# The second LayerNorm of a pre-norm layer, applied on VectorE instead of ScalarE

## The chip, the cores and the metric

The kernel runs on 8 cores of one Trainium2 chip, and each core computes one of the 8 sequences; no core talks to another. The metric is the time on the device in microseconds (us) of the slowest core. TensorE is called PE in the profile, VectorE DVE, ScalarE ACT, GpSimd POOL and SyncE SP.

## The reference

One transformer layer, x of shape (8, 4096, 1024) in f32. Cut to what matters:

```python
x = x + attention(layernorm(x), Wq, Wk, Wv)      # one head of width 1024, causal
x = x + moe(layernorm(x), w1, b1, w2, b2, centroids, w_route)

def layernorm(x, eps=1e-5):
    m, v = mean(x, -1), var(x, -1)
    return (x - m) / sqrt(v + eps)

def moe(x, ...):                                 # 8 experts of 512, the best 2 by the gate
    logits = cosine(x, centroids) + x @ w_route.T
    gates  = softmax of the two largest logits of a token, 0 elsewhere
    h      = gelu(x @ w1[e] + b1[e])             # for every expert e
    return sum_e gates[e] * (h @ w2[e] + b2[e])
```

## The kernel before

A core has 4096 tokens, in 32 tiles of 128. Tokens lie on the partitions where sums over the 1024 features are taken. The kernel has three phases, one after the other.

Phase A1 (up to about 499 us) normalises x, transposes it on PE, and computes Q, K and V. K and V stay in SBUF (the tensor arena), Q goes to DRAM (qt_scr).

Phase A2 (about 499 to 1201 us) is the one that the change touches. It goes over 8 groups g2 of 4 token tiles. For each group:

- SP loads the group's Q (qbuf, L524). The load for group g2 + 1 stands in SP's queue right behind the x tiles of group g2.
- The score burst: for each of 4 g2 + 4 key tiles j, PE computes scores for the 512 queries into one of two PSUM buffers (psc, L538), and ACT takes the exp (probsT, L551). From the third key tile on PE waits for an exp to free its buffer. DVE masks the four diagonal tiles (L559).
- Then for each of the group's four tiles t: PE multiplies the probabilities with V, 3 (t + 1) matmuls into pctx (L588, L590, L593), a PSUM tile with a single buffer, so the next tile's matmuls wait until DVE has read it. DVE takes the reciprocal of the row sum (L607), forms x2b = context / sum + x (L611), sums it and its squares (L614, L615), and computes the variance in small steps (L619 to L626). ACT takes its power of -0.5 by Ln and Exp (L632, L635), DVE computes the offset -mean * rstd (L641), and ACT applies the LayerNorm: ln2 = x2b * rstd + offset, in bf16 (L660). Three more small DVE steps (L643 to L651) and two on ACT (L664, L668) give the token's inverse norm for the cosine.
- Tail A of the tile before (t - 1): PE transposes its ln2 (L429), DVE copies it from PSUM to ln2Ts (L441), POOL's queue stores it to DRAM (L450) and behind it x2b (L452), for phase C. ACT and DVE work on two buffers of x2b, ln2 and ln2Ts.
- Tail B of the tile before that (t - 2): PE computes the routing logits from ln2Ts (L464), DVE copies them (L474) and forms the top two (L477 to L484), ACT takes an exp (expl, L491), DVE makes the gates (L496 to L509).

Each engine runs its instructions in the order of the program. On DVE a tile's sequence is thus L607 to L651 of tile t, L441 of t - 1, L474 to L509 of t - 2. What keeps the buffers apart is a set of waits, of which one matters most here: L607 of tile t waits until the x2 store of tile t - 2 has landed (L603), since L611 writes the same buffer. That store is issued behind L441 of tile t - 2, which DVE runs behind the statistics of tile t - 1. On ACT the exps of the next group's score burst stand behind the LayerNorm, L664, L668 and the expl (L491) of the group's last tile.

Behind the last tile POOL's queue loads w1 (L684) and then w2 (L698) into the arena. Phase C (from about 1201 us) computes the experts in 16 groups of 256 tokens; its first matmuls (L828) wait for w1.

The waits in front of a tile's work on DVE and the LayerNorm on ACT:

```python
v.wait_ge(sPe.h, ctx_done[t])                       # L600
v.wait_ge(sXr[t % 2].h, xr_ld[t])                   # L601
v.wait_ge(sSl[t % 2].h, x2_store[t - 2])            # L603, t >= 2
v.wait_ge(sAc.h, ln2_done[t - 2])                   # L604, t >= 2
v.wait_ge(sAc.h, V["rstd2_%d" % (t - 1)])           # L606, t >= 1
```

Of the kernel before, what the change touches and what calls it, by code (L numbers as in the profile page):

```python
# [20 lines left out]
AF = mybir.ActivationFunctionType  # L21
ALU = mybir.AluOpType
# [17 lines left out]
def build(debug_taps=False):  # L40
# [24 lines left out]
    V = {}  # L65

    with ExitStack() as topctx:
# [10 lines left out]
        stt = E(nc.sbuf_tensor("stt", [128, 20], F32))  # L78
# [21 lines left out]
        sPe = Ctr("sPe")  # L100
        sAc = Ctr("sAc")
        sVe = Ctr("sVe")
# [293 lines left out]
        with ExitStack() as pa2:  # L396
# [4 lines left out]
            x2b = Ea(nc.sbuf_tensor("x2b", [128, 2, D], F32))  # L401
            ln2 = Ea(nc.sbuf_tensor("ln2", [128, 2, D], BF16))
# [12 lines left out]
            ln2_done = [None] * NT  # L415
            ln2T_tr = [None] * NT
# [5 lines left out]

            def emit_a2_tailA(t):
                def a2_pe_tr(pe, t=t):
                    pe.wait_ge(sAc.h, ln2_done[t])
                    if t >= 1:
                        pe.wait_ge(sVe.h, ln2T_cp[t - 1])
                    for kd in range(KD):
                        mm = pe.transpose(ptrA[:, kd * 128:(kd + 1) * 128],  # L429
                                          ln2[:, t % 2, kd * 128:(kd + 1) * 128],  # L430
                                          ident[:])
                    ln2T_tr[t] = sPe.inc(mm)
                blk.tensor(a2_pe_tr)

                def a2_ve3_t(v, t=t):
                    v.wait_ge(sPe.h, ln2T_tr[t])
                    if t >= 2:
                        v.wait_ge(sSl[t % 2].h, x2_store[t - 2])
                        v.wait_ge(sPe.h, rt_done[t - 2])
                    ln2T_cp[t] = sVe.inc(  # L440
                        v.tensor_copy(ln2Ts[:, t % 2, :], ptrA[:]))  # L441
                blk.vector(a2_ve3_t)

                def a2_gp_t(gp, t=t):
                    gc, sub = t // 2, t % 2
                    gp.wait_ge(sVe.h, ln2T_cp[t])
                    dst = ln2t_scr[gc].rearrange("p (kd tc) -> p kd tc", kd=KD)[
                        :, :, sub * 128:sub * 128 + 128]
                    src = ln2Ts[:, t % 2, :].rearrange("p (kd c) -> p kd c", kd=KD)
                    spill_done[t] = sSl[t % 2].inc(gp.dma_start(out=dst, in_=src), 16)  # L450
                    gp.wait_ge(sVe.h, V["st2_%d" % t])
                    x2_store[t] = sSl[t % 2].inc(gp.dma_start(  # L452
                        out=x2_scr[gc, :, sub * 1024:sub * 1024 + 1024],
                        in_=x2b[:, t % 2, :]), 16)
                blk.gpsimd(a2_gp_t)
# [57 lines left out]
            for g2 in range(8):  # L513
# [51 lines left out]
                for tl in range(4):  # L565
                    t = 4 * g2 + tl
# [32 lines left out]
                    def a2_ve_t(v, t=t):  # L599
                        v.wait_ge(sPe.h, ctx_done[t])  # L600
                        v.wait_ge(sXr[t % 2].h, xr_ld[t])  # L601
                        if t >= 2:
                            v.wait_ge(sSl[t % 2].h, x2_store[t - 2])  # L603
                            v.wait_ge(sAc.h, ln2_done[t - 2])  # L604
                        if t >= 1:
                            v.wait_ge(sAc.h, V["rstd2_%d" % (t - 1)])  # L606
                        w = sVe.inc(v.reciprocal(stt[:, 15:16], pctx[:, 1024:1025]))  # L607
                        v.wait_ge(sVe.h, w)
                        x2t = x2b[:, t % 2, :]
                        ctx_ev[t] = sVe.inc(  # L610
                            v.scalar_tensor_tensor(x2t, pctx[:, 0:1024], stt[:, 15:16],  # L611
                                                   xr[:, t % 2, :], ALU.mult, ALU.add))
                        v.wait_ge(sVe.h, ctx_ev[t])
                        v.reduce_sum(stt[:, 0:1], x2t, AX.X)  # L614
                        w = sVe.inc(v.scalar_tensor_tensor(  # L615
                            xr[:, t % 2, :], x2t, 1.0, x2t, ALU.bypass, ALU.mult,
                            accum_out=stt[:, 1:2]))
                        v.wait_ge(sVe.h, w)
                        w = sVe.inc(v.tensor_scalar(stt[:, 2:3], stt[:, 0:1],  # L619
                                                    1.0 / 1024.0, None, ALU.mult))  # L620
                        v.wait_ge(sVe.h, w)
                        w = sVe.inc(v.tensor_scalar(stt[:, 7:8], stt[:, 2:3],
                                                    stt[:, 2:3], -EPS, ALU.mult, ALU.add))
                        v.wait_ge(sVe.h, w)
                        V["st2_%d" % t] = sVe.inc(
                            v.tensor_scalar(stt[:, 3:4], stt[:, 1:2], 1.0 / 1024.0,  # L626
                                            stt[:, 7:8], ALU.mult, ALU.subtract))
                    blk.vector(a2_ve_t)

                    def a2_ac_t(s, t=t):  # L630
# [6 lines left out]

                    def a2_ve2_t(v, t=t):
                        v.wait_ge(sAc.h, V["rstd2_%d" % t])
                        V["negmr2_%d" % t] = sVe.inc(  # L640
                            v.tensor_scalar(stt[:, 6:7], stt[:, 2:3], -1.0,  # L641
                                            stt[:, 5:6], ALU.mult, ALU.mult))
                        w = sVe.inc(v.tensor_scalar(stt[:, 8:9], stt[:, 3:4], -EPS,  # L643
                                                    stt[:, 5:6], ALU.add, ALU.mult))
                        v.wait_ge(sVe.h, w)
                        w = sVe.inc(v.tensor_scalar(stt[:, 9:10], stt[:, 8:9],
                                                    stt[:, 5:6], 1024.0,
                                                    ALU.mult, ALU.mult))
                        v.wait_ge(sVe.h, w)
                        V["t4_%d" % t] = sVe.inc(  # L650
                            v.tensor_scalar(stt[:, 9:10], stt[:, 9:10], 1.0, 1e-24,  # L651
                                            ALU.mult, ALU.add))
                    blk.vector(a2_ve2_t)

                    def a2_ac2_t(s, t=t):
                        s.wait_ge(sVe.h, V["negmr2_%d" % t])
                        if t >= 2:
                            s.wait_ge(sPe.h, ln2T_tr[t - 2])
                        ln2_done[t] = sAc.inc(
                            s.activation(ln2[:, t % 2, :], x2b[:, t % 2, :],  # L660
                                         AF.Identity,
                                         bias=stt[:, 6:7], scale=stt[:, 5:6]))
                        s.wait_ge(sVe.h, V["t4_%d" % t])
                        w = sAc.inc(s.activation(stt[:, 10:11], stt[:, 9:10], AF.Ln))  # L664
                        s.wait_ge(sAc.h, w)
                        rc = 16 + (t % 4)
                        V["rr_%d" % t] = sAc.inc(
                            s.activation(stt[:, rc:rc + 1], stt[:, 10:11], AF.Exp,  # L668
                                         scale=-0.5))
                    blk.scalar(a2_ac2_t)  # L670

                    if t >= 1:
# [49 lines left out]
        with ExitStack() as pc:  # L722
# [40 lines left out]
            for gc in range(16):  # L763
# [97 lines left out]
                for tl in range(2):  # L861
                    t = 2 * gc + tl
# [91 lines left out]
```

## Time and profile before

| What | Value |
|---|---|
| Time, median of 2 runs | 2377.39 us (2368.22 and 2386.56) |
| The profiled execution | 2368.03 us |
| Its span on core 3, the slowest | 2366.5 us (other cores from 2354.0) |
| Busy in the span | PE 1938.5 us (82%), DVE 603.3 (25%), ACT 576.2 (24%), POOL 86.2 (4%) |
| Mean granted clock of PE | 0.906 of full speed on core 3 |
| Window 499 to 1201 us (A2) | PE 552.8 us busy, DVE 240.8, ACT 153.4 |
| L660, LayerNorm on ACT | 32 times, 39.7 us |

The span runs from the first to the last instruction of a core; 1.5 us of the profiled execution lie outside it. A line number is that of the kernel before. "Idle before" is the time in which an engine had nothing to run before an instruction, and the name behind the arrow is what ended it, inferred from the semaphores. PE's busy time includes matmuls at a lowered clock.

### The profile page before, as it was taken

Reading aid. Unit: us, or ns where it says so; the run is one execution under the profiler, and the core shown is the slowest. Engines: PE = TensorE matmul, PEld = TensorE weight load, DVE = VectorE, ACT = ScalarE, POOL = GpSimd, SP = SyncE. Lnnn points to the kernel's source line nnn. Section 1 sums busy time; section 2 is a strip of 40 time slices with the busy share of each in tenths; the row PEclk is TensorE's granted clock in tenths of the full one; section 3 lists DMA queues with packets and bytes.
Section 4 is the critical chain, followed back from the end, with each engine's and each line's share of the span. In section 5 each row is a group of like instructions: output and inputs, shape, how many; then the busy total and the mean of one; then the engine's idle time right before and its main releaser. Section 6 shows DMA issues by size and latency. Waiting matters only on the chain.

```text
span 2366.5 us, 32930 instructions; the slowest of 8 cores (2354.0 to 2366.5 us)
## 1 busy us (share of the span) xinstructions
PE 1938.5 (82%) x12448; PEld 1142.0 (48%) x12448; DVE 603.3 (25%) x1654; ACT 576.2 (24%) x1236; POOL 86.2 (4%) x129
## 2 busy tenths in 40 slices
PE   3888888955677888999934699999999999999988
PEld 2666556722333434443423255555555565555554
DVE  2233222134335223140321122222122212222211
ACT  2333343312221221313111022222111222222111
POOL 0000000000000000000010000000000000000000
PEclk9999999977888999999967799999999999999999
DMA  8211221022223122020179401111111001111100
GB/s 157 69 54 56 61 63 55 28 107 86 67 85 107 36 73 84 24 86 23 55 155 168 90 15 40 36 45 45 45 45 45 28 28 45 36 45 45 45 19 19
DMA packets 41164, 142.81 MB, mean 60 GB/s; under 512 B 4114, under 2 KB 4114, under 8 KB 37938
## 3 DMA queue, kind: packets, MB, share of 16 engines
q0 software_dynamic: 25552, 73.42, 12.4%
q1 hardware_dynamic: 15458, 67.28, 9.1%
q8 instruction: 103, 1.69, 0.3%
q14 instruction: 51, 0.42, 0.1%
HBM read 113.44 MB, written 50.33 MB: 69 GB/s over the span
## 4 chain that ended last, share of the span: by engine, by line
PE 68%; DVE 12%; DMA 7%; issue 5%; ACT 3%; another core or an unknown queue 2%; POOL 1%; DVEq 1%; ACTq 0%; SPq 0%; POOLq 0%
PE ph L828 20%; PE psc L538 10%; PE pout L874 10%; PE pout L876 9%; PE pqk L358 9%; PE pctx L588 3%; DMA x_scr<-x2b 3%; PE pctx L590 3%; DMA wqkv<-wvT 2%; DVE x2b L611 2%; DMA arena<-w1s 2%; DVE gbc L811 1%; PE pbc L802 1%; DVE stt L248 1%
## 5 line engine op out<-in xcount | busy, mean ns | idle before, releaser
L828 PE MATMUL ph<-ln2Tg,arena 128*128 128x256 bf16 x4096 | 490.9, 285 | 31.1 <-DMA arena<-w1s 31.1
L846 ACT ACTIVATE hT<-ph,b_s 128x256 bf16<-128x256 f32 x512 | 242.7, 474 | 880.1 <-PE ph L828 880.1
L828 PEld LDWEIGHTS ph<-ln2Tg,arena 128*128 128x128 bf16 x4096 | 387.7, 102 | 136.4 <-issue 38.4
L874 PE MATMUL pout<-arena,hT 128*128 128x512 bf16 x1024 | 389.7, 381 | 59.0 <-DMA b_s<-b 40.7
L876 PE MATMUL pout<-arena,hT 128*128 128x512 bf16 x1024 | 389.4, 380 | 0.0
L538 PE MATMUL psc<-qbuf,arena 128*128 128x512 bf16 x1152 | 272.1, 401 | 60.6 <-ACT probsT L551 52.8
L358 PE MATMUL pqk<-xlnT,wqkv 128*128 128x256 bf16 x2048 | 260.6, 294 | 72.4 <-ACT qstage L376 60.0
L358 PEld LDWEIGHTS pqk<-xlnT,wqkv 128*128 128x128 bf16 x2048 | 214.6, 105 | 119.2 <-issue 77.1
L588 PE MATMUL pctx<-arena,probsT 128*128 128x512 bf16 x528 | 210.3, 398 | 72.8 <-DVE x2b L611 72.7
L855 DVE TENSOR_TENSOR hT<-hT,gbc 128x256 bf16<-128x256 bf16 x512 | 149.6, 292 | 374.0 <-ACT hT L846 374.0
L538 PEld LDWEIGHTS psc<-qbuf,arena 128*128 128x128 bf16 x1152 | 116.5, 102 | 212.9 <-issue 92.5
L590 PE MATMUL pctx<-arena,probsT 128*128 128x512 bf16 x528 | 212.4, 402 | 0.0
L874 PEld LDWEIGHTS pout<-arena,hT 128*128 128x128 bf16 x1024 | 100.4, 98 | 187.9 <-issue 71.5
L893 DVE TENSOR_TENSOR outsb<-pout,x2g 128x1024 f32<-128x1024 f32 x32 | 39.2, 1225 | 493.9 <-PE pout L882 295.1
L876 PEld LDWEIGHTS pout<-arena,hT 128*128 128x128 bf16 x1024 | 100.4, 98 | 117.9 <-issue 1.6
L551 ACT ACTIVATE probsT<-psc 128x512 bf16<-128x512 f32 x144 | 85.1, 596 | 178.0 <-PE psc L538 178.0
L588 PEld LDWEIGHTS pctx<-arena,probsT 128*128 128x128 bf16 x528 | 53.4, 101 | 142.4 <-issue 88.1
L319 PE MATMUL pv<-wqkv,xlnT 128*128 128x512 bf16 x512 | 113.1, 379 | 1.2 <-DMA wqkv<-wvT 1.2
L802 PE MATMUL pbc<-gT,sel_s 8*128 8x256 bf16 x128 | 32.8, 348 | 75.5 <-DVE gbc L811 45.6
L305 DVE COPY xlnT<-ptr 128x1024 bf16<-128x1024 bf16 x32 | 20.7, 686 | 283.7 <-PE ptr L295 283.7
L593 PE MATMUL pctx<-arena,probsT 128*128 128x1 bf16 x528 | 89.5, 169 | 0.0
L632 ACT ACTIVATE stt<-stt 128x1 f32<-128x1 f32 x32 | 6.5, 203 | 336.7 <-DVE stt L626 336.7
(88 smaller groups left out, 1046.8 us busy)
## 6 DMA issues: line engine op xcount, KB each, us to landing
xbuf<-x SPq DMA_DIRECT2D x32, 512.0 KB, 3.5
xr<-x SPq DMA_DIRECT2D x32, 512.0 KB, 3.7
x_scr<-x2b POOLq DMA_DIRECT2D x32, 512.0 KB, 3.8
x2g<-x_scr SPq DMA_DIRECT2D x16, 1024.0 KB, 7.5
out<-outsb POOLq DMA_DIRECT2D x32, 512.0 KB, 2.9
qt_scr<-qstage POOLq DMA_DIRECT2D x16, 512.0 KB, 3.8
qbuf<-qt_scr SPq DMA_DIRECT2D x8, 1024.0 KB, 6.3
ln2t_scr<-ln2Ts POOLq DMA_DIRECT2D x32, 256.0 KB, 3.2
```

The lines of the kernel that those rows point to most:

```text
L319: mm = pe.matmul(pv[tl][:, half * 512:(half + 1) * 512], xlnT[:, g % 2, kd, tl * 128:(tl + 1) * 128], wqkv[:, 2, kd, half * 512:(half + 1) ...
L358: mm = pe.matmul(pqk[u % 2][:, 0:256], wqkv[:, proj, kd, m * 128:(m + 1) * 128], xlnT[:, g % 2, kd, :], start=(kd == 0), stop=(kd == KD - 1))
L538: mm = pe.matmul(psc[j % 2][:], arena[:, kd * 4096 + j * 128:kd * 4096 + j * 128 + 128], qbuf[:, g2 % 2, kd, :], start=(kd == 0), stop=(kd ...
L551: s.activation(probsT[:, j, :], psc[j % 2][:], AF.Exp, scale=1.0 / 32.0))
L588: pe.matmul(pctx[:, 0:512], lhs, arena[:, base:base + 512], start=st, stop=sp)
L590: pe.matmul(pctx[:, 512:1024], lhs, arena[:, base + 512:base + 1024], start=st, stop=sp)
L593: mm = pe.matmul(pctx[:, 1024:1025], lhs, arena[:, ONESCOL:ONESCOL + 1], start=st, stop=sp)
L828: mm = pe.matmul(ph[hc % 2][:, 0:256], arena[:, kd * 4096 + hc * 128: kd * 4096 + hc * 128 + 128], ln2Tg[:, gc % 2, kd, :], start=(kd == 0 ...
L846: s.activation(hT[:, hc, :], ph[hc % 2][:, 0:256], AF.Gelu, bias=b1s[:, hc:hc + 1]))
L855: V["gm_%d_%d" % (gc, hc)] = sVe.inc(v.tensor_tensor(hT[:, hc, :], hT[:, hc, :], gbc[:, e, :], ALU.mult))
L874: pe.matmul(pout[tl][:, 0:512], lhs, arena[:, b:b + 512], start=(hc == 0), stop=False)
L876: pe.matmul(pout[tl][:, 512:1024], lhs, arena[:, b + 512:b + 1024], start=(hc == 0), stop=False)
```

## The change

The LayerNorm of x2b moves from ACT (one activation with a scale and an offset per token) to DVE (one tensor_scalar, multiply and add with the same two columns). On DVE it stands behind the offset, between what were L641 and L643, with a wait for the offset and, from tile 2 on, for the transposes of tile t - 2. PE's transposes now wait for DVE's counter instead of ACT's. DVE's wait for ln2_done of tile t - 2 is dropped, since the work is its own. Nothing else differs: buffers, DMAs and PE's order are the same.

```diff
--- before.py
+++ after.py
@@ -422,7 +422,7 @@
 
             def emit_a2_tailA(t):
                 def a2_pe_tr(pe, t=t):
-                    pe.wait_ge(sAc.h, ln2_done[t])
+                    pe.wait_ge(sVe.h, ln2_done[t])
                     if t >= 1:
                         pe.wait_ge(sVe.h, ln2T_cp[t - 1])
                     for kd in range(KD):
@@ -601,7 +601,6 @@
                         v.wait_ge(sXr[t % 2].h, xr_ld[t])
                         if t >= 2:
                             v.wait_ge(sSl[t % 2].h, x2_store[t - 2])
-                            v.wait_ge(sAc.h, ln2_done[t - 2])
                         if t >= 1:
                             v.wait_ge(sAc.h, V["rstd2_%d" % (t - 1)])
                         w = sVe.inc(v.reciprocal(stt[:, 15:16], pctx[:, 1024:1025]))
@@ -637,9 +636,17 @@
 
                     def a2_ve2_t(v, t=t):
                         v.wait_ge(sAc.h, V["rstd2_%d" % t])
-                        V["negmr2_%d" % t] = sVe.inc(
+                        w = sVe.inc(
                             v.tensor_scalar(stt[:, 6:7], stt[:, 2:3], -1.0,
                                             stt[:, 5:6], ALU.mult, ALU.mult))
+                        V["negmr2_%d" % t] = w
+                        v.wait_ge(sVe.h, w)
+                        if t >= 2:
+                            v.wait_ge(sPe.h, ln2T_tr[t - 2])
+                        ln2_done[t] = sVe.inc(
+                            v.tensor_scalar(ln2[:, t % 2, :], x2b[:, t % 2, :],
+                                            stt[:, 5:6], stt[:, 6:7],
+                                            ALU.mult, ALU.add))
                         w = sVe.inc(v.tensor_scalar(stt[:, 8:9], stt[:, 3:4], -EPS,
                                                     stt[:, 5:6], ALU.add, ALU.mult))
                         v.wait_ge(sVe.h, w)
@@ -653,13 +660,6 @@
                     blk.vector(a2_ve2_t)
 
                     def a2_ac2_t(s, t=t):
-                        s.wait_ge(sVe.h, V["negmr2_%d" % t])
-                        if t >= 2:
-                            s.wait_ge(sPe.h, ln2T_tr[t - 2])
-                        ln2_done[t] = sAc.inc(
-                            s.activation(ln2[:, t % 2, :], x2b[:, t % 2, :],
-                                         AF.Identity,
-                                         bias=stt[:, 6:7], scale=stt[:, 5:6]))
                         s.wait_ge(sVe.h, V["t4_%d" % t])
                         w = sAc.inc(s.activation(stt[:, 10:11], stt[:, 9:10], AF.Ln))
                         s.wait_ge(sAc.h, w)
```

DVE's queue in the middle of A2, one tile, from the offset to the routing scalars of two tiles before, in the kernel before (stt is the tensor of per-token scalars, sPe, sAc, sVe and sSl are the counters of PE, ACT, DVE and the stores):

```order
L641 TENSOR_SCALAR stt<-stt 128x1 [waits sAc]
L643 TENSOR_SCALAR stt<-stt 128x1
L646 TENSOR_SCALAR stt<-stt 128x1 [waits sVe]
L651 TENSOR_SCALAR stt<-stt 128x1 [waits sVe]
L442 UNCONDITIONAL_BRANCH
L441 COPY ln2Ts<-ptrA 128x1024 [waits sPe,sSl1]
L486 UNCONDITIONAL_BRANCH
L474 COPY rt<-prt 128x16 [waits sPe,sAc]
L477 SCALAR_TENSOR_TENSOR logit<-rt,stt 128x8 [waits sVe]
L481 MAX top<-logit 128x8 [waits sVe]
L484 TENSOR_SCALAR stt<-top 128x1 [waits sVe]
```

The same place on DVE in the changed kernel, whose lines have moved by a few (L640 is the offset, L647 the LayerNorm, L650 to L658 the three steps for the norm; ln is the tensor ln2):

```order
L640 TENSOR_SCALAR stt<-stt 128x1 [waits sAc]
L647 TENSOR_SCALAR ln<-x2b,stt 128x1024 [waits sVe,sPe]
L650 TENSOR_SCALAR stt<-stt 128x1
L653 TENSOR_SCALAR stt<-stt 128x1 [waits sVe]
L658 TENSOR_SCALAR stt<-stt 128x1 [waits sVe]
L442 UNCONDITIONAL_BRANCH
L441 COPY ln2Ts<-ptrA 128x1024 [waits sPe,sSl0]
L486 UNCONDITIONAL_BRANCH
L474 COPY rt<-prt 128x16 [waits sPe,sAc]
L477 SCALAR_TENSOR_TENSOR logit<-rt,stt 128x8 [waits sVe]
L481 MAX top<-logit 128x8 [waits sVe]
L484 TENSOR_SCALAR stt<-top 128x1 [waits sVe]
```

The LayerNorm has come in between the offset and the three small steps, in front of L441 and L474.

ACT's queue around the end of a tile and the expl of two tiles before, in the kernel before:

```order
L632 ACTIVATE stt<-stt 128x1 [waits sVe]
L635 ACTIVATE stt<-stt 128x1 [waits sAc]
L670 UNCONDITIONAL_BRANCH
L660 ACTIVATE ln<-x2b,stt 128x1024 [waits sVe,sPe]
L664 ACTIVATE stt<-stt 128x1 [waits sVe]
L668 ACTIVATE stt<-stt 128x1 [waits sAc]
L492 UNCONDITIONAL_BRANCH
L491 ACTIVATE expl<-logit,stt 128x8 [waits sVe]
```

The same place on ACT in the changed kernel:

```order
L635 UNCONDITIONAL_BRANCH
L631 ACTIVATE stt<-stt 128x1 [waits sVe]
L634 ACTIVATE stt<-stt 128x1 [waits sAc]
L670 UNCONDITIONAL_BRANCH
L664 ACTIVATE stt<-stt 128x1 [waits sVe]
L668 ACTIVATE stt<-stt 128x1 [waits sAc]
L492 UNCONDITIONAL_BRANCH
L491 ACTIVATE expl<-logit,stt 128x8 [waits sVe]
```

The activation L660 with its two waits is gone; the two small activations behind it stay where they were.

## Rows read from the trace of the kernel before

**Rows 1.** The page, part 4: the chain that ended last, by engine.
```profile
PE 68%; DVE 12%; DMA 7%; issue 5%; ACT 3%; another core or an unknown queue 2%; POOL 1%; DVEq 1%; ACTq 0%; SPq 0%; POOLq 0%
```

**Rows 2.** Waits in A2: engine line <- releaser: us, times, longest us.
```profile
DVE stt L607 <- PE pctx L593: 81.1, 13, 12.6
PE pctx L588 <- DVE x2b L611: 72.7, 23, 7.9
PE psc L538 <- ACT probsT L551: 52.8, 7, 10.6
DVE stt L607 <- DMA x_scr<-x2b: 51.7, 15, 6.6
...
DVE stt L607 <- PE prt L464: 7.4, 2, 4.8
```

**Rows 3.** Chain in order of time, tiles 8-9: start us, us, what.
```profile
632.42 1.29 DVE x2b L611
...
638.76 0.70 DVE ln2Ts L441
...
640.77 3.83 DMA x_scr<-x2b
645.10 1.29 DVE x2b L611
```

**Rows 4.** Timeline, tile 3: start, us, engine, line, operation, [idle before].
```profile
538.12 0.21 DVE L641 TENSOR_SCALAR stt<-stt 128x1 f32<-128x1 f32 x1 [0.69 <-ACT stt L635]
538.25 0.20 DVE L643 TENSOR_SCALAR stt<-stt 128x1 f32<-128x1 f32 x1
538.49 1.24 ACT L660 ACTIVATE ln<-x2b,stt 128x1024 bf16<-128x1024 f32 x1 [0.47 <-DVE stt L643]
538.56 0.21 DVE L646 TENSOR_SCALAR stt<-stt 128x1 f32<-128x1 f32 x1
...
539.12 0.69 DVE L441 COPY ln2Ts<-ptrA 128x1024 bf16<-128x1024 bf16 x1
...
539.73 0.16 DVE L474 COPY rt<-prt 128x16 f32<-128x16 f32 x1
...
541.06 1.06 ACT L551 ACTIVATE probsT<-psc 128x512 bf16<-128x512 f32 x2
...
541.78 0.58 PE L538 MATMUL psc<-qbuf,arena 128*128 128x512 bf16 x1 [8.64 <-ACT probsT L551]
```

**Rows 5.** Groups of instructions: L614, L162, and L474 in A2.
```profile
L614 DVE TENSOR_REDUCE stt<-x2b 128x1 f32<-128x1024 f32 x32 | 39.0, 1220 | 3.3
...
L162 DVE TENSOR_SCALAR cnormbf<-centf,cstat 8x1024 bf16<-8x1024 f32 x1 | 0.7, 740 | 0.7 <-ACT cstat L157 0.7
...
L474 DVE COPY rt<-prt 128x16 f32<-128x16 f32 x31 | 5.1, 164 | 0.0
```

**Rows 6.** Chain in order of time, tile 31, DVE's queue.
```profile
1188.67 0.02 DVEq L603
...
1188.74 0.02 DVEq L604
```

**Rows 7.** Chain in order of time, stores before tiles 2 and 3.
```profile
514.64 5.08 DMA x_scr<-x2b
...
528.44 3.83 DMA x_scr<-x2b
```

**Rows 8.** Chain in order of time, from A2 to C.
```profile
1202.46 41.10 DMA arena<-w1s
```

**Rows 9.** Timeline, PE, first context matmul of tiles 18 and 22.
```profile
821.70 0.58 PE L588 MATMUL pctx<-arena,probsT 128*128 128x512 bf16 x1 [4.55 <-DVE x2b L611]
...
921.31 0.38 PE L588 MATMUL pctx<-arena,probsT 128*128 128x512 bf16 x1 [1.85 <-DVE x2b L611]
```

**Rows 10.** Windows, tiles 18 and 22: us, busy, PEclk, DMA, GB/s.
```profile
821.70:833.30 11.60, 11.60 (x59) 4.97 (x60) 5.88 (x21) 2.24 (x6) 1.40 (x2) 0.75 0.54 203
921.30:931.90 10.60, 10.59 (x71) 5.10 (x72) 5.89 (x21) 2.24 (x6) 1.41 (x2) 1.00 0.59 204
```

## Prediction

> **What bounds the kernel now.** I read the page's chain first: TensorE holds 68% of it, DVE 12%, DMA 7% [rows 1]. TensorE bounds the whole, but the change lies in phase A2 alone (the window 499 to 1201 us), so the next view is the waits of that stretch [rows 2]. TensorE waits 72.7 us there, 23 times, for DVE to finish x2b (L611), and 52.8 us, 7 times, for an exp on ACT (L551) in a score burst. So TensorE is not what sets the pace of many tiles. The reason is the third view: DVE's first instruction of a tile (L607) was released 13 times by TensorE's context matmuls, 15 times by the landing of an x2 store, and twice by a rather late L464.
>
> The chain in order of time shows the ring behind those 15 [rows 3]. Tile 8's L611 starts at 632.42; DVE works through statistics and small scalars and reaches the copy of ln2Ts (L441, for tile 7) at 638.76; that copy releases POOL, which issues the ln2T store and then the x2 store (640.77); that one lands 3.83 us later and lets tile 9 begin, whose L611 starts at 645.10. The ring takes 645.10 - 632.42 = 12.7 us per tile, whatever TensorE does. Tile 22's 69 context matmuls take 10.6 us at the full granted clock [rows 10], that is 0.46 us x (t+1) for tile t, so only tiles late in the phase outlast the ring. DVE is busy for 25% of the span and yet every instruction it runs between L607 and L441 is on this ring.
>
> Besides, there is a hand-off at the end of each group of four tiles [rows 4]: L441 (539.12), then L474 directly behind it (539.73), the routing scalars, ACT's expl, and only then the exp of the next group's first scores (541.06), for which TensorE has waited 8.64 us. ACT's queue has that exp behind expl, and expl waits for DVE.
>
> **The change part by part.** *The new DVE instruction.* 32 applications of LayerNorm (128x1024, f32 to bf16) leave ACT, where one takes 1.24 us [rows 4], and come to DVE as TENSOR_SCALAR. The nearest row is L162: the same operation, f32 to bf16, 1024 elements per partition, on 8 partitions, with one column operand where the new one has two: 740 ns [rows 5]. The upper bound is L614, a DVE pass over the same f32 data at 1220 ns [rows 5]. I take 0.74, the row of the same operation and types; below it I have no row, and for two operands I expect nothing less.
>
> *Its place.* It stands between L641 and L643, in front of L441. In before, L643 starts 0.13 us after L641, as it doesn't depend on it (538.12, 538.25). The new instruction does depend on L641's result, and a dependent small step starts 0.31 us after the one before (538.25 to 538.56 [rows 4]). One more wait on the queue costs 0.07 us, the distance of two satisfied waits (1188.67, 1188.74 [rows 6]). The next instruction can start about as the big one ends. So L643, and L441 with it, move back by 0.32 + 0.07 + 0.74 - 0.08 (overlap with the tail) - 0.13 = 0.92 us. The wait on ln2_done at L604 is gone, which gives back 0.07 us at each L607. A tile on the ring therefore gets 0.85 us longer; at an operation of 1.22 us it would be 1.33 us.
>
> *Tiles on the ring.* The 15 released by the store, tile 1 (DVE alone has no idle before it), and of the two put down to L464 I count one: 17 tiles. Six of them are the third tiles of the first six groups (2, 6, 10, ... 22), where the store collides with the load of qbuf: it lands after 5.08 us against 3.83 in the next tile [rows 7]. There a store issued later meets less of the other transfer, so part of the delay is swallowed; bounds 0 and 0.85 us, and I take 0.5. Sum: 11 x 0.85 + 6 x 0.5 = 12.4 us.
>
> *Hand-offs.* Seven, and all of them run through L441: 7 x 0.92 = 6.4 us. TensorE's 8.64 us of waiting shows that nothing covers it. *The end of A2.* L441 of tile 31 releases POOL's stores, and behind them in its queue lies the w1 load, whose 41.10 us phase C waits for [rows 8]: 0.92 us. *Tiles paced by TensorE.* 14 of them: DVE has slack, and they keep only the gain of the dropped wait, 14 x 0.07 = -1.0 us. In sum 12.4 + 6.4 + 0.9 - 1.0 = 18.7, say +19 us.
>
> *What ACT gains.* 32 x 1.24 = 40 us of ACT time, and nothing of the end. Its two small scalars behind the LayerNorm (L664, L668) now wait for DVE's L651, 0.9 us later than in before, but they end before L441 does, and the next thing on ACT needs DVE's L484. The transposes on TensorE want ln2 a tile later, when it is long done. The DMA count and the other engines' order stay.
>
> The profiled execution took 2368.03 us (span 2366.5 and 1.5 around it), so the sum gives 2387. The median shown is 2377.39, of two runs 18 us apart, of which the profiled one equals the lower. I put the forecast 4 us above the sum, at 2391, for a median that again may hold a longer run. About 2% (47 us) is what a measurement of this kernel can tell from no change, and +19 lies within it.
>
> **The rivals.** *DVE is idle enough, and the op gets cheaper (faster).* The chain names ACT's L660 at eight places, the first at 538.49. If it were truly on the path, there and at the end of A2, DVE's 0.74 in place of 1.24 would give 8 x 0.5 = 4 us, and the dropped wait 2 us: 2362. Against it: L660 ends at 539.73, just as L474 starts, but L474 starts then in any case, since L441 (539.12 + 0.69) has only then drained; its row shows 0.0 us of idle over 31 instances [rows 5]. It decides at tile 9: does L611 still start 12.7 us after tile 8's? The Trainium skill ("Perfetto Trace Analysis", section Optimizing Scalar/DVE Operations) says that an operation which either engine can do is faster on DVE where a performance mode applies, unless DVE is saturated; at 25% busy, that rule speaks for this rival, and I hold the ring of rows 3 against it.
>
> *The pass takes one element per cycle.* 1.22 us, as L614: 11 x 1.33 + 6 x 1.0 + 8 x 1.40 - 1.0 = 31 us, 2399, with a long median 2408. For it: two column operands, which no row has.
>
> *The transfers swallow it.* If the stores of all 15 tiles landed when other traffic lets them, there remain two tiles (1.7), hand-offs and end (7.3), less 1.0: +8, or 2376. Against it: the ring's store lands after 3.83 us outside the third tiles, which leaves no queue to hide in.
>
> *The clock.* Tile 18's matmuls began after 4.55 us of waiting, tile 22's after 1.85 us [rows 9]; the granted clock was 0.75 in the one and 1.00 in the other [rows 10]. The low level is 1.2 GHz, the high one 2.4. Longer waits could bring the low one to tiles such as 19 and 22 (tile 18 lost 2.8 us to it, 11.6 against 19 x 0.46; past their slack in the ring I put 1.5 us each), and to more of the seven score bursts, which can lose or win up to 3 us each: 2387 + 3 + 21 = 2411 at worst. The bursts already follow long waits (52.8 us in 7), so I expect no more of it.
>
> **How the numbers follow.** Forecast (+13 to +25 us): 0.70. One element per cycle: 0.08. Swallowed: 0.10. Clock: 0.06. Faster through ACT: 0.06. The range, 2371 to 2411, leaves out the last and a little of the clock case. Faster by over 2% would need 47 us from a stretch that waits for ACT only 53: 0.01. Slower by over 2% needs the slow pass and the clock together: 0.03. Within: 0.96.
>
> **What would show it.** DVE's new row with 0.74 us; ring period 13.5 instead of 12.7 us (tiles 8 to 9); L607's waits for the store unchanged in number or 17 to 18; TensorE's wait for L611 and for L551 up by about 0.9 us each time; phase C unchanged in length and about 19 us later. A ring still at 12.7, or a pass of 1.2 us, would prove me wrong, as would a change of phase A1 or C.

## The result, and the profile after

The changed kernel is slower: the ratio of its time to that of the kernel before is 1.011, with a 95% interval of 1.008 to 1.014, so about 26 us on 2368. The medians over all executions are 2410.65 us (24 runs) and 2379.84 us (23 runs); they also hold executions in which a die or a pair of cores ran long at a lower clock, and every ratio in this text leaves the longest of these out.

The cores of the profiled execution tell two things. The columns are the core's span and the mean clock that TensorE was granted:

```profile
core 0: 2395.6 us, clock 0.889
core 1: 2402.3 us, clock 0.888
core 2: 2373.1 us, clock 0.904
core 3: 2377.8 us, clock 0.904
core 4: 2375.1 us, clock 0.905
core 5: 2378.2 us, clock 0.907
core 6: 2369.0 us, clock 0.907
core 7: 2376.2 us, clock 0.905
```

Six cores stand at 2369 to 2378 us, some 15 above their spans in before (2354 to 2366.5). Cores 0 and 1 have a lower clock and take 20 to 30 us more. So one part of the loss lies in every core, and another in a pair of cores only. All 25 executions of the changed kernel here have at least one such pair; of the 23 runs of before beside them no clocks by core are on record. The page's core is number 1; for the first part I read core 3, the one whose rows stand ahead of the prediction.

The groups of instructions of core 3, the new row and that of the copy behind L441:

```profile
L647 DVE TENSOR_SCALAR ln<-x2b,stt 128x1024 bf16<-128x1024 f32 x32 | 26.0, 812 | 5.5 <-DVE stt L640 5.3
...
L474 DVE COPY rt<-prt 128x16 f32<-128x16 f32 x32 | 5.3, 165 | 0.0
```

The LayerNorm takes 812 ns on DVE, against 1241 on ACT. L474 still has no idle before it.

The waits of core 3 in phase A2 (engine line, releaser, us in total, times, longest), which answer to [rows 2]:

```profile
DVE stt L606 <- PE pctx L593: 73.8, 13, 12.5
PE pctx L588 <- DVE x2b L610: 73.2, 24, 7.0
PE psc L538 <- ACT probsT L551: 63.9, 7, 11.4
DVE stt L606 <- DMA x_scr<-x2b: 47.3, 16, 6.6
```

TensorE's wait in front of the score bursts went from 52.8 to 63.9 us in 7. DVE's wait for the store is no longer than before: at an ordinary tile of the ring (tile 13) it is 2.54 us before and 2.46 after, since DVE arrives later and the store lands later by as much. That the sum is smaller (51.7 to 47.3) comes from the third tiles of the groups, tile 10 for one with 4.46 and 2.86. The number of tiles put down to the store (15 and 16 here) differs from core to core, 13 to 15 before and 14 to 18 after.

The chain of core 3 in order of time (start, us, what), tiles 12 to 13, one round of the ring, to be held against [rows 3]:

```profile
720.98 1.29 DVE x2b L610
...
726.71 0.81 DVE ln L647
...
728.32 0.70 DVE ln2Ts L441
...
730.32 3.83 DMA x_scr<-x2b
...
734.59 1.30 DVE x2b L610
```

From L610 to L610 it takes 13.6 us, where before it took 12.7. The store lands after the same 3.83 us. From L610 to L441 it is 7.34 us, against 6.34 in [rows 3]; 0.81 of the chain now bears the name of L647.

The hand-off of tile 3 on core 3 (timeline), to be held against [rows 4]:

```profile
538.95 0.81 DVE L647 TENSOR_SCALAR ln<-x2b,stt 128x1024 bf16<-128x1024 f32 x1 [0.18 <-DVE stt L640]
539.68 0.21 DVE L650 TENSOR_SCALAR stt<-stt 128x1 f32<-128x1 f32 x1
...
540.55 0.69 DVE L441 COPY ln2Ts<-ptrA 128x1024 bf16<-128x1024 bf16 x1
...
542.49 1.06 ACT L551 ACTIVATE probsT<-psc 128x512 bf16<-128x512 f32 x2
...
543.21 1.01 PE L538 MATMUL psc<-qbuf,arena 128*128 128x512 bf16 x2 [9.50 <-ACT probsT L551]
```

TensorE waits 9.50 us for the first exp, where it waited 8.64. The later scalars on ACT (L664, L668) end at 541.05, before DVE's L441 drains and L474 starts (541.16), so they don't set the hand-off. The margin is 0.1 us, and no run separates this rival: in the kernels below they move together with the LayerNorm.

### The profile page after: what moved, and what is told of

Read it like the earlier page. It is cut to its first block, busy times and chain, and to the rows that moved or that the text cites. A ratio compares the mean times of both kernels' runs of the same rounds, so it can differ in the third digit from the quotient of the medians.

```text
span 2402.3 us, 32900 instructions; the slowest of 8 cores (2369.0 to 2402.3 us)
## 1 busy us (share of the span) xinstructions
PE 1969.9 (82%) x12448; PEld 1149.8 (48%) x12448; DVE 628.9 (26%) x1686; ACT 540.2 (22%) x1204; POOL 86.2 (4%) x129
## 3 DMA queue, kind: packets, MB, share of 16 engines
q0 software_dynamic: 25552, 73.42, 12.4%
## 4 chain that ended last, share of the span: by engine, by line
PE 69%; DVE 13%; DMA 7%; issue 5%; ACT 3%; another core or an unknown queue 2%; POOL 1%; DVEq 1%; ACTq 0%; SPq 0%; POOLq 0%
PE ph L828 20%; PE psc L538 11%; PE pout L874 9%; PE pout L876 9%; PE pqk L358 9%; PE pctx L588 4%; PE pctx L590 3%; DMA x_scr<-x2b 3%; DMA wqkv<-wvT 2%; DVE x2b L610 2%; DMA arena<-w1s 2%; DVE gbc L811 1%; PE pbc L802 1%; DVE stt L248 1%
## 5 line engine op out<-in xcount | busy, mean ns | idle before, releaser
L538 PE MATMUL psc<-qbuf,arena 128*128 128x512 bf16 x1152 | 292.1, 422 | 64.3 <-ACT probsT L551 55.8
L588 PE MATMUL pctx<-arena,probsT 128*128 128x512 bf16 x528 | 215.5, 408 | 71.5 <-DVE x2b L610 71.5
L590 PE MATMUL pctx<-arena,probsT 128*128 128x512 bf16 x528 | 219.5, 416 | 0.0
L588 PEld LDWEIGHTS pctx<-arena,probsT 128*128 128x128 bf16 x528 | 54.9, 104 | 145.3 <-issue 103.6
L593 PEld LDWEIGHTS pctx<-arena,probsT 128*128 128x128 bf16 x528 | 54.9, 104 | 75.2 <-issue 31.2
```

What stands on the lines that cost most here:

```text
L538: mm = pe.matmul(psc[j % 2][:], arena[:, kd * 4096 + j * 128:kd * 4096 + j * 128 + 128], qbuf[:, g2 % 2, kd, :], start=(kd == 0), stop=(kd ...
L588: pe.matmul(pctx[:, 0:512], lhs, arena[:, base:base + 512], start=st, stop=sp)
L590: pe.matmul(pctx[:, 512:1024], lhs, arena[:, base + 512:base + 1024], start=st, stop=sp)
L593: mm = pe.matmul(pctx[:, 1024:1025], lhs, arena[:, ONESCOL:ONESCOL + 1], start=st, stop=sp)
```

## The experiments

All ran on 8 cores beside runs of the kernel before on the same chip. Three chips took part, and they differ in how often a pair of cores (0 and 1, 2 and 3, and so on) falls to a lower clock. I therefore read two numbers: the ratio of the times, and the span of the cores whose clock did not fall. For the second I take each pair of each execution whose mean granted clock is at least 0.9025, the slower core of it, and the median of these, called the clear span below. A pair under 0.9025 is called low. A2 is the time from the first instruction of tile 0 (L607) to that of tile 31, as the mean of the clear cores of the profiled execution.

| Kernel | Clear span | A2 | Ring | Ratio to before (95%) |
|---|---|---|---|---|
| before | 2363 | 685.7 | 12.51 | |
| changed | 2377 | 700.6 | 13.44 | 1.011 (1.008 to 1.014), 1.017 (1.013 to 1.020), 1.007 (1.003 to 1.010) |
| LayerNorm behind the gates | 2359 | 683.7 | 12.47 | 0.999 (0.996 to 1.003) |
| LayerNorm twice | 2400 | 720.8 | 14.15 | 1.038 (1.028 to 1.049) |
| on ACT, and again on DVE | 2375 | 701.4 | 13.47 | none: one time, 2383.0 us |
| wait of L604 dropped | 2359 | 682.0 | 12.44 | 0.997 (0.993 to 1.000) |
| in front for three tiles of four | 2373 | 696.5 | 13.44 | 1.009 (1.004 to 1.013) |
| in front for the fourth only | 2367 | 691.0 | 12.45 | 1.014 (1.009 to 1.019) |
| early store, LayerNorm on ACT | 2312 | 651.1 | 10.19 | none: one time, 2354.2 us |
| early store, LayerNorm on DVE | 2343 | 669.6 | 11.10 | 0.987 (0.985 to 0.989) |
| early store, wait dropped, ACT | 2312 | 638.7 | 10.12 | 0.978 (0.973 to 0.982) |

Ring is the shortest step from one tile's L607 to the next in the profiled execution (the steps to tiles 1 and 2 left out), as the mean over the clear cores. The profiled execution of the LayerNorm done twice had no pair above 0.9025; its A2 and ring are those of cores 0 and 1, at 0.901 and 0.900. Its clear span rests on three pairs. The clear span of before differs little between the three chips: 2363.1, 2364.6 and 2362.7 us. A2 of before is that of the first comparison's profile.

**The LayerNorm on DVE, behind the gates.** Only its place in DVE's queue differs from the changed kernel.

```diff
 a2_ve2_t:   # offset, then
-    v.wait_ge(sVe.h, w); ln2_done[t] = sVe.inc(v.tensor_scalar(ln2 ...))
+    if t == NT - 1: ...          # as in the changed kernel
 ...
     emit_a2_tailA(t - 1); emit_a2_tailB(t - 2)
+    if t < NT - 1: ln2_done[t] = sVe.inc(v.tensor_scalar(ln2 ...))
```

> The LayerNorm stays on DVE, but stands behind the gates of tile t - 2 (only tile 31 keeps its place in front), where DVE otherwise waits for the x2 store. Ring theory (what costs is DVE time between L607 and L441): the ring goes from 13.6 back to 12.6 us per tile, phase A2 between the L607 of tiles 0 and 31 from 700 to 684 us on the cores with an undisturbed clock, the time to that of before, ratio 0.998 to 1.002. Rival 'the move itself costs' (a LayerNorm on DVE lowers TensorE's clock or disturbs the stores wherever it stands): still 8 to 25 us slower than before.

Measured: ratio 0.999, clear span 2359 us, ring 12.47. The chain on core 3, tiles 8 to 9, has the old period, and the LayerNorm isn't in it:

```profile
627.71 1.29 DVE x2b L610
...
634.05 0.70 DVE ln2Ts L441
...
636.06 3.87 DMA x_scr<-x2b
...
640.36 1.29 DVE x2b L610
```

In the timeline of DVE it stands inside the store's flight, and DVE still waits behind it:

```profile
637.53 0.81 DVE L682 TENSOR_SCALAR ln<-x2b,stt 128x1024 bf16<-128x1024 f32 x1
640.09 0.17 DVE L606 RECIPROCAL stt<-pctx 128x1 f32<-128x1 f32 x1 [1.75 <-DMA x_scr<-x2b]
```

The same instruction, on the same engine, costs nothing there that these runs can tell. The fair kernel to hold it against is the one below that only drops the wait of L604, as this one has dropped it too: the clear span is 2359 in both, the ring 12.47 against 12.44, A2 683.7 against 682.0. Of its 40 pairs of cores 2 had a low clock, of those of before beside it 11 of 76. What costs is the place. The rival "the move itself costs" falls.

**The LayerNorm twice.**

```diff
         ln2_done[t] = sVe.inc(v.tensor_scalar(ln2 ...))
+        v.wait_ge(sVe.h, V["ln2x_%d" % (t - 1)])     # t >= 1
+        V["ln2x_%d" % t] = sVe.inc(v.tensor_scalar(ln2x ...))   # same inputs, scratch output
```

> The changed kernel with a second LayerNorm on DVE right behind the first, into a scratch buffer that nobody reads. Ring theory: 0.73 to 0.85 us more per ring tile (ring of 14.3 us), as much more in front of each score burst, A2 717 to 720 us on undisturbed cores, ratio to before 1.014 to 1.022. Rival 'the ring gives little, the rest is clock': A2 under 710 us there.

Measured: A2 720.8 us on cores 0 and 1, the nearest to clear ones, 20 more than the changed kernel; clear span 2400, which is 23 more. The chain of core 1 (its L607 is the first instruction of a tile), tiles 8 to 9:

```profile
639.63 0.18 DVE stt L607
...
646.36 0.81 DVE ln2x L654
...
647.96 0.70 DVE ln2Ts L442
...
649.96 3.83 DMA x_scr<-x2b
...
653.95 0.18 DVE stt L607
```

14.3 us a round. The timeline of the same place:

```profile
645.63 0.81 DVE L648 TENSOR_SCALAR ln<-x2b,stt 128x1024 bf16<-128x1024 f32 x1 [0.18 <-DVE stt L641]
646.36 0.81 DVE L654 TENSOR_SCALAR ln2x<-x2b,stt 128x1024 bf16<-128x1024 f32 x1
```

The second instruction starts 0.73 us after the first, and the ring grows by 14.15 - 13.44 = 0.71. The ratio, 1.038, lies above what was expected (1.014 to 1.022). Most pairs of this kernel had a low clock (21 of 24), on a chip where before had 19 of 28. So the ratio is no measure of the ring alone; whether the longer ring has a part in the lower clock, this run doesn't tell.

**On ACT as before, and again on DVE.** The kernel before with a second LayerNorm at the changed kernel's place, into a scratch buffer.

```diff
         V["negmr2_%d" % t] = sVe.inc(...)
+        v.wait_ge(sVe.h, V["negmr2_%d" % t])
+        sVe.inc(v.tensor_scalar(ln2x[:], x2b[:, t % 2, :], stt[:, 5:6], stt[:, 6:7], ...))
```

> The kernel before, with ACT's LayerNorm and all its waits kept, and a second one on DVE at the changed kernel's place that writes a scratch buffer nobody reads. Ring theory: as the changed kernel, ring 13.6 us plus the 0.07 us of the kept wait, A2 700 to 703 us, ratio to before 1.008 to 1.012. Rival 'taking 1.24 us off ACT gave something back that hid a larger loss': 1.013 or more; rival 'the later norm scalars on ACT are what costs': the same here, as L651 is moved too, so this run doesn't tell that one apart.

Measured: A2 701.4, clear span 2375, both within 2 us of the changed kernel. Whether ACT does its 1.24 us or not makes no difference that these runs show. The time of 2383.0 stands alone and carries no interval.

**The wait of L604 dropped**, all else as in before.

> The kernel before without the wait for ln2_done at L604 (what it orders is ordered by the wait at L606 as well). By the distance of two satisfied waits on DVE: 0.07 us off every tile, ring 12.60, A2 shorter by 2 us, ratio 0.998 to 1.000, not to be told from before by the time alone. Rival 'the wait is free, its time lies beside another wait': ring still 12.67.

Measured: ring 12.44 for 12.51, clear span 2359 for 2363, ratio 0.997 with an interval that just reaches 1. The 0.07 us are seen in the ring; 30 tiles of it would be 2 us, and the 4 us of the two spans are no more than that with their scatter.

**The two halves of the change.** In the first kernel the LayerNorm stands in front for the tiles inside a group and behind the gates for the fourth, in the second the other way round.

```diff
-    (always)                        ln2 in front of the norm's scalars
+    if t % 4 != 3 or t == NT - 1:   ln2 in front;   otherwise behind the gates   # first kernel
+    if t % 4 == 3:                  ln2 in front;   otherwise behind the gates   # second kernel
```

> LayerNorm on DVE in the changed kernel's place for the first three tiles of each group (and for tile 31), behind the gates for the fourth, whose LayerNorm stands in the hand-off. Ring theory: periods inside the groups as in the changed kernel (sum +8 us), hand-offs as in before (sum within 2 us), undisturbed cores +9 us. Clock theory by the length of the wait in front of a burst: share of low pairs as before's; if the ring itself lowers the clock, as the changed kernel's.

> The opposite: in front only for the fourth tile of each group, behind the gates for the other three. Ring theory: periods inside the groups as before's (less 0.07 us each), hand-offs +0.9 each (sum +6), undisturbed cores +5 us. Clock theory by the length of the wait in front of a burst: share of low pairs as the changed kernel's; otherwise as before's.

Measured: clear spans 2373 and 2367, that is +10 and +4 over before, and the whole change has +14. The ring half has the early place inside the groups, the hand-off half at their ends. In A2 it is +10.8 and +5.3, together 16 for 15. The sums of the periods divide as they should: in the clear cores the seven hand-offs sum to 355 us in the first kernel and 363 in the second, with 356 in before and 362 in the changed kernel; inside the groups it is 341 and 328, with 330 and 338. Inside the groups the first kernel has 3 us more than the changed kernel, which no run explains. Apart from that the two parts of the loss on clear cores are separate, and they add. The ratios don't divide so: 1.009 for the first and 1.014 for the second, which has the smaller loss on clear cores, beside 1.007 for the whole change on the same chip. Of all pairs, 14 of 48 and 7 of 24 were low, the same share as the changed kernel's there.

**The changed kernel again, on two chips.**

> The changed kernel once more, unedited, for its slowest core beside the others. Ring theory alone: cores with an undisturbed clock stand 15 us above before's, and the slowest core as well, ratio 1.006 to 1.008. Rival 'a second part comes from TensorE's clock': the slowest core stands 8 us or more above the undisturbed ones and lies at a granted clock of 0.89 to 0.90, ratio 1.009 or more, and the extra time sits in the score bursts.

> The changed kernel beside before and the next three on one chip. Ring theory: cores with an undisturbed clock +15 us over before's. Clock theory (besides the ring, the change makes it likelier that a pair of cores falls to a lower clock in the score bursts): of the pairs of cores over all executions clearly more than before's lie under a granted 0.9025, and the time of the slowest core is 8 us or more above the undisturbed ones. Rival 'the low pairs belong to the chip': the same share as before's.

Measured: clear span 2377 us on both, as in the first comparison (on the first of the two chips this is one pair of one execution). The ratios are 1.017 and 1.007. In the profiled execution of the first chip, whose eight cores all had a clock under 0.90, A2 is 735.9 us in the mean, 35 more than on the clear cores of the first comparison, and 27 of these lie in the seven periods with a burst. On the first of the two chips 23 of 24 pairs of the changed kernel lay below 0.9025, and 19 of 28 of before; on the second 17 of 56, and 23 of 92. The ring theory's share, 12 to 15 us on clear cores by the before of the same chip, is the same everywhere. What comes on top belongs to the clock and differs from chip to chip: a low pair of the changed kernel stood 7 us and more above 2377, half of the 49 in the first comparison over 25. Over all pairs the second chip shows hardly a larger share for the changed kernel (30% and 25%), so the clock theory isn't confirmed. But it isn't excluded either. On that chip it was mostly cores 2 and 3 that fell, in 10 of 23 executions of before, and in 10 of 14 of the changed kernel, 9 of 12 of the ring half and 6 of 6 of the hand-off half. I chose that pair after seeing the numbers, so they are a hint and no proof. Whether the change makes a low pair likelier stays open.

How a low pair looks is seen in the windows of the score burst before tile 16 (us, busy by engine, granted clock, DMA). The first row is core 1 of the changed kernel's first profile, which lay low:

```profile
780.70:819.80 39.10, 39.10 (x143) 15.90 (x144) 1.24 (x7) 10.46 (x18) 0.00 (x0) 0.78 0.07 21
```

Core 3 of the same execution:

```profile
774.60:806.90 32.30, 32.28 (x143) 14.36 (x144) 1.24 (x7) 10.51 (x18) 0.00 (x0) 0.95 0.08 25
```

The same 143 matmuls at a granted 0.78 and 0.95: 6.8 us in one burst. DVE, ACT and DMA do much the same in both. The seven periods with a burst sum to 385 us on core 1 and 364 on core 3; that is 21 of the 24.5 us between the two cores.

**The early store.** If the ring is what costs, then its largest link, the store, should go. Here the x2 store of a tile is issued as soon as L611 has written it, on its own semaphore; ln2T keeps its place and its semaphore. The waits of L441 and of phase C for these stores follow along and aren't shown.

```diff
     blk.vector(a2_ve_t)
+    def a2_gp_x2(gp, t=t):
+        gp.wait_ge(sVe.h, ctx_ev[t])
+        x2_store[t] = sXs[t % 2].inc(gp.dma_start(out=x2_scr[...], in_=x2b[:, t % 2, :]), 16)
 a2_gp_t:
-    gp.wait_ge(sVe.h, V["st2_%d" % t])
-    x2_store[t] = sSl[t % 2].inc(gp.dma_start(out=x2_scr[...], in_=x2b[...]), 16)
 a2_ve_t:
-    v.wait_ge(sSl[t % 2].h, x2_store[t - 2])
+    v.wait_ge(sXs[t % 2].h, x2_store[t - 2])
```

> The kernel before (LayerNorm on ACT), with the x2 store of a tile issued on POOL's queue right behind L611, on a semaphore of its own, instead of behind the ln2T store. Ring theory: the store's landing leaves the ring; a tile takes DVE's own 10.8 us instead of 12.7 until TensorE's matmuls outlast it (from about tile 17), the hand-offs stay. Gain 20 to 40 us, ratio 0.983 to 0.992. Rival 'TensorE or another wait takes its place': under 8 us of gain.

> The changed kernel with the same early store. Ring theory: DVE's own sequence is now the ring, so its LayerNorm still costs 0.9 us per tile paced by DVE and per hand-off: 12 to 20 us slower than the early store with the LayerNorm on ACT. Rival 'the LayerNorm only hurt because it delayed the store': the two within 5 us.

> The best version so far: LayerNorm on ACT, the x2 store of a tile issued behind L611 on its own semaphore, and the wait of L604 dropped. Ring theory: ring 10.1 us, undisturbed cores 52 to 54 us under before's (as 2307 against 2360), ratio 0.977 to 0.985 with the low-clock pairs of this version, which the first run of the early store had in every execution. Rival 'the shorter waits are given back in clock': over 0.985.

Measured with the LayerNorm on ACT: clear span 2312 us, 51 under before, more than the 20 to 40 expected. With the wait of L604 dropped as well: 2312, ratio 0.978 (0.973 to 0.982), the best version of this study, 51 us under before where 52 to 54 were expected. DVE's timeline of that one, core 3, tiles 8 to 9 (L603 is the first instruction of a tile, L442 the copy of ln2Ts, L506 the gates):

```profile
609.56 0.17 DVE L603 RECIPROCAL stt<-pctx 128x1 f32<-128x1 f32 x1 [3.38 <-PE pctx L590]
...
616.18 0.69 DVE L442 COPY ln2Ts<-ptrA 128x1024 bf16<-128x1024 bf16 x1
...
619.48 0.23 DVE L506 TENSOR_SCALAR gates_tm<-gated,stt 128x8 bf16<-128x8 f32 x1
619.79 0.17 DVE L603 RECIPROCAL stt<-pctx 128x1 f32<-128x1 f32 x1
```

The round takes 10.2 us, DVE has no idle in front of the second L603, and no transfer stands in it. I had put DVE's own sequence at 10.8.

With the LayerNorm on DVE and the early store the ring is 11.10, again 0.9 longer, so the instruction costs DVE time even where it delays no store. A place behind the gates would probably no longer hide it, as DVE has no idle left there (not tried). That kernel is faster than before (0.987), but its profiled execution is 31 us slower in A2 than the best version, where I expected 12 to 20 in the time. Inside the groups it is 14 us (296 for 282). The rest is in the periods with a burst (374 for 357): 7 hand-offs of 0.9, and some 11 us of clock in the periods of the bursts before tiles 8, 12 and 16, which were long on all eight cores (37, 49 and 54 us, where the best version has 33, 42 and 51). The same three lengths stand on cores 2 to 5 of the early store with the LayerNorm on ACT, of the same chip, while cores 0 and 1 of that execution have 33, 42 and 51. The windows of the burst before tile 12, with the start of that tile's context matmuls, first on its core 0:

```profile
652.20:684.00 31.80, 31.80 (x159) 14.46 (x158) 0.97 (x5) 8.36 (x14) 0.00 (x0) 0.95 0.01 4
```

and on its core 2:

```profile
654.40:692.40 38.00, 37.71 (x154) 15.97 (x156) 0.97 (x5) 8.36 (x14) 0.00 (x0) 0.78 0.01 3
```

One program, one execution, and a granted clock of 0.95 and 0.78. So the long bursts occur with the LayerNorm on ACT too. The table's 2343 for the kernel with the LayerNorm on DVE holds them: the early-store kernels reach clocks of 0.914 to 0.92, and the limit of 0.9025 lets pairs at 0.904 to 0.908 pass. The four pairs of that kernel at 0.914 and above have spans of 2327 to 2331 us, and the three such pairs of the early store with the LayerNorm on ACT, on the same chip, 2311 to 2312. At like clocks the LayerNorm on DVE thus costs 18 to 19 us, within the 12 to 20 expected.

## Why the prediction was right

The forecast was slower by 19 us and within 2%; it came out slower by 14 us on clear cores and by 26 in the ratio of the slowest ones. The mechanism was right, and the ring and the hand-offs account for the 14. The time itself was right with luck: against a forecast of 2391 in a range of 2371 to 2411, the median is 2410.65, 0.35 us under the upper end. What carried it there is the lower clock of pairs of cores, for which the sum had no term; the forecast of the median had put 4 us on top for a longer run. Point by point:

- *The new instruction.* Taken at 0.74 us from L162 on 8 partitions; it takes 0.81 on 128. "The pass takes one element per cycle" fell: the second column operand didn't bring it near 1.22.
- *Its place.* 0.92 us was forecast for L441, and 0.85 for the ring, with the wait of L604 given back. With 0.81 in the same sum the two are 0.99 and 0.92. Measured: the hand-offs grew by 0.94 on average (362.3 less 355.7, by 7), and the ring by 0.93 (13.44 less 12.51). The given-back wait shows as 0.07 in the kernel that only drops it, and as 0.07 off each of the last three tiles of the changed kernel, which TensorE paces.
- *Tiles on the ring.* The 11 full tiles at 0.85 were right in kind. The six third tiles were put at 0.5, and measured 0.2 in the mean of the clear cores: where the store meets the load of qbuf, most of the delay is swallowed. On core 3 the store that tile 10 waits for was issued at 653.80 in before, while the load landed at 657.59, and at 659.49 in the changed kernel, with the load landing at 660.96. Its transfer in the two chains:

```profile
653.80 5.77 DMA x_scr<-x2b
```

```profile
659.49 4.23 DMA x_scr<-x2b
```

The six such stores took 33.0 us in before and 27.7 in the changed kernel. Two other tiles (7 and 23) even got shorter, by 0.3 and 0.8 us, which I haven't traced. So the periods inside the groups grew by 8.3 us where the sum had 11.9 (12.4 less 7 of the 14 dropped waits). This is the term that was mis-sized.
- *Hand-offs.* 7 x 0.92 = 6.4 forecast, 5.9 with the other 7 dropped waits, 6.6 measured. This was the firmest term, as TensorE's wait was in the row before. Singly they grew by 0.5 to 1.5 us; the agreement is one of the sum.
- *The end of A2.* The 0.9 us is too little to be seen in the 1177 us behind it (1177.2 before, 1177.8 after).
- *ACT.* Nothing was forecast for its relief, and the kernel that does both agrees, within 2 us. The rival that read the chain's ACT L660 as a real link fell with it: the chain names a releaser that had ended at the same moment as the true one. The Trainium skill ("Perfetto Trace Analysis", Optimizing Scalar/DVE Operations) says that DVE is the faster engine for an operation which either can do, where a performance mode applies, unless DVE is saturated. That held for the instruction, 0.81 for 1.24 us, and not for the kernel, with DVE busy 25% of the span before the change.
- *The transfers swallow it* held for the third tiles, as said, and not for the ordinary ones, whose store landed after the same 3.83 us.
- *The clock* was a rival at 0.06, and as far as these runs show it is most of what separates 14 from 26 us: the slowest core of most executions is one of a low pair. But low pairs occur in before too, on the same chips. What I had wrong is where it strikes. I looked for it before single tiles and allowed each burst 3 us, 21 in all; core 1 lost 21 us in the bursts against core 3, but up to 8.6 in one of them and nothing in the last two, and it fell together with core 0 alone. What makes a pair fall stays open, and so whether the change has a part in it: its own three ratios (1.007, 1.011, 1.017) differ more between chips than the clear span does (2377 each time), and the half of the change at the hand-offs had a ratio of 1.014 with only 4 us on clear cores.

## What to carry to other kernels

An engine that is busy a quarter of the time can still have a stretch in which every microsecond counts. Before work is moved onto it, follow the chain for one round and ask between which two instructions the new one will stand; the same instruction, moved behind the one that releases the store, was free. And if a round contains the landing of a store that merely waited its turn in a queue, try to issue that store when its data is ready: here it gave 51 us, where the shift of work between engines cost 14.

## What the runs showed that I had not expected

The clock of TensorE falls for whole score bursts, and the cores fall in pairs. In 116 executions (the changed kernel, the LayerNorm behind the gates, the ring half, and the runs of before beside them) 153 pairs held a core under 0.90, and in every one its neighbour (0 with 1, 2 with 3, and so on) had the same clock to within 0.005. They come from 77 executions, in 68 of which another pair of the chip kept 0.90 or more. The neighbours work on different sequences. A burst either ran at about 0.95 or at 0.78 in the rows above.

Two DVE instructions of 0.81 us each, with no data between them, started 0.73 us apart where the LayerNorm is done twice, so the duration in a row overstates a little what one more costs.
